# Moving a few setup and tail instructions inside the engines' in-order streams of a fused attention and feed-forward kernel

## The diff under test

No instruction is added or taken away; some move within the list of their engine.

- Slot 65 (`tail` 1), DVE: `attention_norm(0)` goes ahead of `largest`, the maximum that the softmax of the last unit begins with.
- Slot 65, ACT: the three weight casts and `highs(0)` go from round 0, behind the squares of `oN`, to the place ahead of everything else in that slot that belongs to a unit `u1` or `u2` (there is none left in this slot) and ahead of those squares.
- POOL: `attention_rstd(1)` goes from slot 66, behind `add_heads_output`, to the end of slot 65.
- Slot 1, ACT: `high_x(3)` goes from round 1 to round 2, behind `values` and `gates`.
- Slot 1, DVE: `low_x(2)` goes from before `descend(1)` into round 1, behind `silu_v`; `low_x(3)` goes from round 2 to round 3.
- Slot 0, DVE: `beta_rows(1)` goes from the end of round 8 to round 7, ahead of the convolution taps there.

```diff
@@ POOL
-                    if s.tail == 2 and i == 0:
-                        attention_rstd(pool, 1)
...
-                if s.tail in (0, 3):
-                    attention_rstd(pool, 2 * s.tail // 3)
+                if s.tail in (0, 1, 3):
+                    attention_rstd(pool, (0, 1, None, 2)[s.tail])
@@ ACT
                     nc.scalar.activation(W[:, :], work_ps[:, 1, :], ACT.Copy).then_inc(aT_done, 1)
+                if s.tail == 1:
+
+                    act.wait_ge(ffn["q_in"], 48)
+                    for i, dst in enumerate((wg_r, wu_r, wd_r)):
+                        nc.scalar.activation(dst.rearrange("p k n -> p (k n)"), q8[:, i, :].bitcast(I8),
+                                             ACT.Copy).then_inc(ffn["cast"], 1)
+                    highs(act, 0)
...
                             nc.scalar.activation(fexp[:, c * P:(c + 1) * P], oN[:, c * P:(c + 1) * P], ACT.Square,
                                                  accum_out=ssqo[:, u4.par % 2, c:c + 1]).then_inc(osq_done, 1)
-                    if s.tail == 1 and r == 0:
-
-                        act.wait_ge(ffn["q_in"], 48)
-                        for i, dst in enumerate((wg_r, wu_r, wd_r)):
-                            nc.scalar.activation(dst.rearrange("p k n -> p (k n)"), q8[:, i, :].bitcast(I8),
-                                                 ACT.Copy).then_inc(ffn["cast"], 1)
-                        highs(act, 0)
...
-                    if s.n == 1 and r == 1:
-                        high_x(act, 3)
                     if u2 and r == 2:
                         values(act, u2)
                     if u1 and r == 2:
                         gates(act, u1)
                     if s.n == 0 and r == 2:
                         high_x(act, 1)
+                    if s.n == 1 and r == 2:
+                        high_x(act, 3)
@@ DVE
+                if s.tail == 1:
+                    attention_norm(dve, 0)
                 if u3 and not (u1 and u1.h and u1.par == 0):
                     largest(dve, u3)
-                if s.tail == 1:
-                    attention_norm(dve, 0)
...
-                if s.n == 1:
-                    low_x(dve, 2)
                 if u2:
                     descend(dve, u2, 1)
...
+                    if s.n == 1 and r == 1:
+                        low_x(dve, 2)
                     if u1 and r == 2:
                         silu_w(dve, u1)
...
                     if s.n == 1 and r == 2:
                         first_lows(dve, 2)
                         beta_rows(dve, 2)
-                        low_x(dve, 3)
                     if s.n == 0 and r == 3:
                         low_x(dve, 1)
+                    if s.n == 1 and r == 3:
+                        low_x(dve, 3)
...
-                    if s.n == 1 and r == 7:
-                        beta_rows(dve, 3)
+                    if s.n < 2 and r == 7:
+                        beta_rows(dve, (1, 3)[s.n])
...
-                    if s.n == 0 and r == 8:
-                        beta_rows(dve, 1)
```

## The program it belongs to

```python
def _L0_attn_ref(h, ...):            # x: (4, 512, 256), 16 heads of 128
    q = short_conv(h @ Wq, cq); k = short_conv(h @ Wk, ck)
    v = short_conv(h @ Wv, cv); w = l2norm(short_conv(h @ Ww, cv))
    g = jax.nn.log_sigmoid(h @ Wf1 @ Wf2); beta = jax.nn.sigmoid(h @ Wb)
    # scan over time: Sk, Sv decay with exp(g) and gain beta*w; softmax of q.Sk reads Sv
    o = gsa2_scan(q, k, v, w, g, beta)
    gate = h @ Wg1 @ Wg2 + bg2
    o = o * rsqrt(mean(o * o) + EPS) * norm_w * sigmoid(gate)
    return o @ Wo
...
x = _layernorm(x + _L0_attn_ref(x, ...))
x = _layernorm(x + _L0_ffn_ref(x, w_gate, w_up, w_down, s_gate, s_up, s_down))   # int8 weights
```

## Baseline

| | |
|---|---|
| median of 3 runs | 1993.89 us (1990.53 to 1994.02) |
| the profiled execution | 1993.89 us, span 1992.2 us |
| PE busy | 1924.7 us (97%) |
| DVE busy | 1774.9 us (89%) |
| ACT busy | 1394.8 us (70%) |
| POOL busy | 1333.1 us (67%) |
| chain that ended last | PE 81%, POOL 8%, DVE 6%, issue 3% |

### Profiler output for the unedited kernel

How to read it: one execution, slowest core, us unless ns; L and a number is a source line. 1 busy time by engine, 2 the same in 40 slices (tenths; PEclk the granted TensorE clock), 3 DMA queues, 4 the chain that set the end, 5 groups by cost and what they waited for, 6 DMA issues and landing times.

```text
span 1992.2 us, 41500 instructions
## 1 busy us (share of the span) xinstructions
PE 1924.7 (97%) x12192; PEld 1626.1 (82%) x12192; DVE 1774.9 (89%) x4096; ACT 1394.8 (70%) x3986; POOL 1333.1 (67%) x2289
## 2 busy tenths in 40 slices
PE   7999999999999999999999999999999999999797
PEld 6778888888888888888888888888888888887686
DVE  5699999999999999999999999999999999998587
ACT  4477777777777777777777777777777777776542
POOL 4377676776677676777677676777677676766343
PEclk8899999999999999999999999999999999999898
DMA  3021111111111111111111111111111111112300
GB/s 78 1 58 23 27 34 23 27 24 33 26 24 26 26 34 22 29 24 33 26 24 26 27 34 20 30 24 33 26 24 26 26 35 17 21 22 51 64 11 33
DMA packets 53646, 58.51 MB, mean 29 GB/s; under 512 B 14897, under 2 KB 44721, under 8 KB 53425
## 3 DMA queue, kind: packets, MB, share of 16 engines
q0 software_dynamic: 9216, 33.56, 11.4%
q1 hardware_dynamic: 44208, 22.29, 4.0%
HBM read 20.19 MB, written 37.75 MB: 29 GB/s over the span
## 4 chain that ended last, share of the span: by engine, by line
PE 81%; POOL 8%; DVE 6%; issue 3%; ACT 1%; DMA 1%; POOLq 0%; DVEq 0%; ACTq 0%
PE proj_ps L718 15%; PE mix_ps L802 11%; PE V_ps L773 10%; PE work_ps L927 7%; PE work_ps L933 7%; PE tr_ps L742 6%; PE V_ps L751 5%; PE work_ps L1572 5%; PE proj_ps L397 4%; PE work_ps L822 3%; PE mix_ps L809 2%; POOL w_lo L370 2%; PE tr_ps L782 2%; PE work_ps L824 2%; DVE conv L587 1%
## 5 line engine op out<-in xcount | busy, mean ns | idle before, releaser
L587 DVE SCALAR_TENSOR_TENSOR conv<-proj_ps,coefs,conv 128x511 f32<-128x511 f32 (+2 forms) x768 | 561.2, 731 | 10.1 <-ACT conv L347 3.1
L298 POOL TENSOR_TENSOR W<-W,tot 128x256 f32<-128x256 f32 x384 | 255.7, 666 | 244.5 <-PE mix_ps L802 244.4
L1055 POOL TENSOR_TENSOR A_lev<-A,masks 128x256 f32<-128x256 f32 x448 | 319.3, 718 | 0.3 <-ACT A L414 0.2
L802 PE MATMUL mix_ps<-W,U 128*128 128x128 f32 x1792 | 294.2, 286 | 9.9 <-POOL W L298 4.5
L773 PE MATMUL V_ps<-A_lev,UT 128*128 128x128 f32 x1792 | 286.4, 283 | 1.4 <-DVE V_ps L683 1.4
L802 PEld LDWEIGHTS mix_ps<-W,U 128*128 128x128 f32 x1792 | 255.7, 191 | 35.7 <-issue 20.2
L711 DVE COPY_PREDICATED A<-masks,mix_ps 128x256 f32<-128x256 uint32 x448 | 268.6, 600 | 6.6 <-PE mix_ps L802 6.5
L580 DVE TENSOR_TENSOR wT<-wT,tot 128x128 f32<-128x128 f32 x768 | 233.5, 344 | 40.3 <-DVE U L563 1.8
L773 PEld LDWEIGHTS V_ps<-A_lev,UT 128*128 128x128 f32 x1792 | 237.9, 193 | 23.2 <-DVE V_ps L683 23.0
L356 ACT ACTIVATE th<-conv 128x512 f32<-128x512 f32 x256 | 162.3, 634 | 105.5 <-DVE conv L587 104.6
L718 PE MATMUL proj_ps<-hT_hi,w_hi 128*128 128x512 f32 x512 | 222.8, 435 | 4.0 <-DVE conv L587 2.1
(11 more groups left out here) (200 smaller groups left out, 4769.9 us busy)
## 6 DMA issues: line engine op xcount, KB each, us to landing
head_sum<-y_sb POOLq DMA_DIRECT2D x64, 512.0 KB, 6.5
w_raw<-in_L_attn_Ww SPq DMA_DIRECT2D x16, 128.0 KB, 2.2
w_raw<-in_L_attn_Wq SPq DMA_DIRECT2D x16, 128.0 KB, 2.2
w_raw<-in_L_attn_Wk SPq DMA_DIRECT2D x16, 128.0 KB, 2.3
w_raw<-in_L_attn_Wv SPq DMA_DIRECT2D x16, 128.0 KB, 2.2
wo_raw<-in_L_attn_Wo SPq DMA_DIRECT2D x16, 128.0 KB, 2.0
head_sum<-in_L_attn_hidden_states SPq DMA_DIRECT2D x1, 2048.0 KB, 11.1
acc<-head_sum SPq DMA_DIRECT2D x4, 512.0 KB, 3.8
```

The costliest lines, as they stand in the source:

```text
L298: nc.gpsimd.tensor_tensor(w, w, block_tot(u3.par, lev, 0), ALU.mult).then_inc(W_step, 1)
L587: nc.vector.scalar_tensor_tensor(y_, proj_ps[:, CONV_BANK[i], 0:T - back], filt(u, i, KW - 1 - back), y_, ALU.mult, ALU.add).then_inc(conv ...
L802: last = nc.tensor.matmul(mix_ps[:, half, p * P:(p + 1) * P], Ulev(u3, lev)[:, p * P:(p + 1) * P], after_odd(W[:, p * T // 2:(p + 1) * T / ...
L1055: nc.gpsimd.tensor_tensor(dst, diag_after_odd(lev), mask_cols(lev), ALU.mult)\
```

## On the chip

The edit cost 0.95% of the run time.

| | before | after |
|---|---|---|
| median | 1993.82 us | 2012.57 us |
| profiled execution | 1993.89 us, span 1992.2 us | 2009.03 us, span 2007.3 us |
| PE busy | 1924.7 us | 1927.6 us |
| DVE busy | 1774.9 us | 1775.8 us |

The changed kernel is slower: ratio 1.0095, 95% interval 1.0083 to 1.0108, that is +18.9 us (16.5 to 21.5). The busy time of each engine is the same within 3 us, so what was added is idle time. The forecast was slower, by 13 us, 2007 us (1999 to 2012). The direction and the places were right; the size was too small, and the time lies above the range.

What follows compares the result with a forecast made beforehand. The prediction took PE to set the time in the middle of the kernel, with delays only in slots 1 and 65. It summed 1993.9 + 8.0 (tail) + 5.0 (slot 1) to about 2007 us, range 1999 to 2012.

Steps and rivals of the forecast that it cites:

- The steady part: Middle of the kernel: PE sets the time and nothing moves there.
- The norm of sequence 0 ahead of the maximum: Slot 65, DVE: the maximum starts near 1851.2 instead of 1849.04 us, +2.2 us at the head of the chain.
- High parts ahead of the squares: Slot 65, ACT: squares wait for PE's transposes; POOL's next W +7.0 us, about 0.7 regained, leaving +6.3.
- the delay passes unchanged: Slot 65 onward: the +6.3 us counts in full towards the tail's +8.0 us.
- POOL's power for sequence 1 ahead of the store: End of slot 65, POOL: the store, which waited only for y_sb, comes about 1.7 us later.
- the later low parts of x: Slot 1: PE starts 2.4 us later for low_x(2), and its product after low_x(3) is 2.7 us later.
- Half of these 5.1 us is absorbed: Slot 1: half may be absorbed where DVE or PE idled later in the slot; +5.0 us counted for setup.
- the earlier beta of sequence 1: Setup, beta_rows(1) moved earlier: adds up to 0.8 us, within the +5.0 us counted.

## Afterwards

### Why the prediction had the direction right and the size wrong

The main cause of the slowdown is the order of the instructions: the changed kernel took 18.9 us more (ratio 1.0095), and no engine's busy time grew by more than 3 us. Each engine works through its list in order, so an instruction that was moved ahead of another makes that one wait for all that it waits for itself. In slots 1 and 65, where PE already waited for other engines, this lengthened PE's waits. With the moves in slots 65 and 66 alone (the tail) the kernel took 8.8 us more (ratio 1.0044), with the moves in slots 0 and 1 alone (the setup) 7.6 us more (1.0038). The largest single cause is the pair of high parts of y, `highs(0)`, that ACT now makes ahead of the squares of oN, which POOL waits for: with the casts still ahead of the squares, but the high parts behind them, the tail's loss fell from 8.8 to 3.0 us, and the stretch in the trace from DVE's statistics of sequence 0 to those of sequence 2, by which the tail is measured here, from 42.69 to 37.19 us (33.81 us before). The Trainium skill, Trainium Architecture — The Big Picture, in Inside one NeuronCore, says that every engine has an instruction stream of its own and that they synchronize only through semaphores. The trace agrees: ACT sat idle 3.74 us in front of the high parts, until transposes on PE were done, while the input of the squares (oN) had been there since 1853.6 us, 16.6 us earlier.

Step by step, in the tail with all times counted from the start of the statistics of sequence 0:

- **The steady part is set by PE and doesn't move.** Right. Between PE's last product of slot 1 and the statistics of sequence 0 the two traces differ by 0.4 us in some 1760 us (1763.34 and 1763.73 us).
- **The norm of sequence 0 ahead of the maximum on DVE costs 2.2 us.** Right: the maximum starts at 4.44 instead of 2.30 us, +2.1 us.
- **High parts ahead of the squares: POOL's next W is 7.0 us late, and the product of level 4 on PE, which needs that W, 6.3 us late.** Right within 0.4 us: 6.6 and 6.3 us (15.12 to 21.67 us, 16.14 to 22.47 us).
- **From there on the delay passes unchanged, 6.3 us.** Wrong; this is the step of the tail that failed. At the end of the second half of the output product with wo, a few instructions later on PE, the delay is 8.6 us (22.06 to 30.70 us). The forecast had priced PE's work behind the new wait at the durations of the old trace, where the level 5 product took 0.68 us and the two halves with wo 1.13 and 1.03 us. In the changed kernel PE waits 4.03 us ahead of level 4, the granted clock is 0.50 (1.2 GHz) from 1863 to 1879 us, and the same took 1.20, 2.07 and 1.91 us. The wait did not lower the clock, which was at 0.50 ahead of level 4 in both kernels; it put off the return to full level (in the kernel before the mean is 0.91 from 1863 to 1871 us). When ten products that nobody reads filled the wait, with the moves of the tail alone, the three took 0.69, 1.13 and 1.03 us, and the tail in the trace was 2.0 us shorter (40.65 instead of 42.69 us); the times, ratio 1.0039 (1.0024 to 1.0054) against 1.0044 (1.0027 to 1.0061), don't tell the two apart. The Trainium skill, TensorE: Matmul & The Clock Gate, in What's actually happening, gives TensorE two levels, 1.2 GHz after idling and 2.4 GHz when busy. The traces agree on the levels: the first half with wo took 2.07 us at a granted clock of 0.50 and 1.13 us at 1.00.
- **POOL's power for sequence 1 ahead of the store of a head's output (y_sb) costs 1.7 us.** Too high: the store starts 0.92 us behind the end of y_sb instead of 0.51 us, +0.4 us, because the statistics on DVE that the power needs were done before y_sb this time. With the high parts behind the squares again it costs 1.25 us. The tail came to +9.1 us in the profile; the forecast was 8.0.
- **In slot 1 the later low parts of x cost PE 2.4 us (sequence 2) and 2.7 us (sequence 3).** Right as waits of PE: 0.51 became 3.01 us, and a wait of 2.82 us is new.
- **Half of these 5.1 us is absorbed later in the slot, the earlier beta of sequence 1 (`beta_rows(1)`) adds up to 0.8 us: +5.0 us.** Wrong, and inconsistent in itself, since half of 5.1 and 0.8 is 3.4; this is the step of the setup that failed. In sum nothing was absorbed. From the low part of g in slot 0 to the statistics of sequence 0 the changed kernel takes 7.15 us more (0.55 of them in slot 0, where `beta_rows(1)` moved), the kernel with the setup moves alone took 7.6 us more (5.0 to 10.2) than the kernel before, and with only the high and low part of sequence 3 moved it took 4.8 us more (2.8 to 6.6) for a new wait of 2.82 us. Inside slot 1 the delay shrank and grew. It was 5.3 us behind `first_products(2)`, the products behind the first wait, because to the 2.5 us of longer wait came some 2.8 us of slower products: about 1.2 us at the beginning of the slot, ahead of the wait, and the rest behind it (these twelve took 4.2 instead of 2.9 us, at a clock of 0.50 from 54 to 56 us, where it was 1.00 before). Of these 5.3 us, 1.8 were made good ahead of the second wait, 0.7 of them where PE had waited for another engine anyway, the rest in a stretch with a higher clock than before (0.83 against 0.72 from 60 to 70 us). With the second wait the delay was 6.3 us, and 6.6 us at the statistics. So idle time did absorb something, but the slower products took more than that.

So a forecast of 13 us stood against 16.5 us in the profiles, without the chance difference of 1.4 us ahead of slot 1, and against 18.9 us (16.5 to 21.5) in the times. The missing parts in the profiles are about 2.2 us of setup and 2.3 us of slower clock in the tail, less 1.3 us at the store, and 0.3 us behind the tail. What makes up the rest, between 16.5 and 18.9 us, stays open. It goes together with the clock: the five executions of the changed kernel with a mean granted clock of 0.983 to 0.985, the profiled one among them, took 2008.47 to 2010.5 us, the eight with 0.980 or 0.981 took 2011.68 to 2014.18 us. Where in the kernel the longer ones lose it is not shown. Behind the longer waits of slot 1 is a candidate: with the setup moves alone the clock was 0.50 from 80 to 90 us and 0.82 from 90 to 100 us, and the distance from slot 1 to the statistics of sequence 0 was 8.7 us longer than before, where the profile of the changed kernel had 0.66 and 1.00 and 6.6 us. With products in those waits the clock was 0.74 and 1.00 and the distance 6.1 us longer, but the ratios, 1.0028 (1.0017 to 1.0038) and 1.0038 (1.0025 to 1.0051), overlap. Not run alone were the norm ahead of the maximum, the power ahead of the store, the low part of sequence 2 and `beta_rows(1)`; their costs are read from the traces.

### What to carry to other kernels

Before an instruction is moved ahead in an engine's list, look at what it waits for and not only at how long it takes: 5.5 us of casts ahead of the squares cost nothing, two copies of 0.6 us that waited for another engine cost 5.5 us. Price the work behind a new wait of TensorE at the durations that the trace has for the lower clock as well, and put both into the range. Don't count on idle time later in the list to absorb a delay without naming the wait that absorbs it: here half was assumed, and of the 5.3 us of delay in slot 1 only 0.7 us went into a wait that was there anyway.

### What the runs showed of the hardware that was not expected

A longer wait of PE can cost more than itself, even where the clock is low already. In slot 65 the granted clock was 0.50 before the wait of 4.03 us and stayed there until about 1883 us, where without the wait it had returned to full level between 1863 and 1865 us; the stretch from level 4 to the end of the products with wo took 8.2 instead of 5.9 us. Ten unread products in that wait, 4.03 us of PE time, brought the clock back to full between 1867 and 1869 us and took 2.0 us off the tail in the trace, while the time of the kernel did not separate from that with the wait empty.

The clock also moved ahead of all changes: the first 28 us had a mean granted clock of 0.88 before, 0.94 in the changed kernel and 1.00 in two others, with the same instructions in the same order up to there, and PE's first product of slot 1 started at 38.21, 37.37, 35.63 and 36.30 us (the second and the last with `beta_rows(1)` moved, which makes it 0.55 us later). Two profiles whose difference is below one per cent are therefore better compared by distances from a mark than by their times. That has its own spread too: from slot 1 to slot 65 four kernels with the same instructions in the same order took 1807.98 to 1809.36 us.
